# Half Hadamard sums on TensorE with sums and differences on VectorE in the first stage, a third buffer for down weight pieces, and an own place for the K2 loads

## The diff under test

In the first stage TensorE forms two half sums of 8 products for each pair of output blocks: A over the first 8 feature blocks, B over the other 8. ScalarE copies A and takes |A| and |B|, GpSimd adds |A| + |B|, which is the larger of |A + B| and |A - B|, VectorE forms A + B and A - B (the two output blocks) from the copy of A and from B in PSUM, and the maximum is taken of the sums of magnitudes. The weight pieces go through two buffers instead of three, on the SyncE queue with the token stores, and the magnitude sums and the quantisation of a chunk are dealt over its slots; `wvs` and `pw` are loaded later. In `_up` the down weight pieces have three buffers, `mx` and `diag` share one buffer, and the order of quantisation, conversion and stores is changed. In the attention each K2 load is issued as soon as the last tile that used its buffer is computed, no longer behind that tile's store.

```diff
-        wst = [sb(f"wst{i}", [128, 2048]) for i in range(3)]
+        wst = [sb(f"wst{i}", [128, 2048]) for i in range(2)]
+    MAGS = [(c, k) for c in (1, 2, 3) for k in (0, 2, 4, 8, 12, 14)] + [(4, k) for k in range(14)]
-        pm, mx, diag, rm1 = sb("npm", [128, 512]), sb("nmx", [128, 512]), sb("ndiag", [128, 512]), sb("rm1", [128, 4])
+        mx, diag, rm1 = sb("nmx", [128, 512]), sb("ndiag", [128, 512]), sb("rm1", [128, 4])
+        ebuf, absA, absB = ([sb(f"{n}{i}", [128, 512]) for i in range(2)] for n in ("neb", "naA", "naB"))
...
+                def both(j):
+                    e.wait_ge(aba, j + 1)
+                    e.wait_ge(abb, j + 1)
+                    e.tensor_tensor(absA[j % 2][:, :], absA[j % 2][:, :], absB[j % 2][:, :],
+                                    AO.add).then_inc(asum, 1)
...
+                for j in range(32):
+                    both(j)
+                    if j == 9:
+                        e.wait_ge(xnd, 12)
+                        e.dma_start(out=wvs[:, :, :].rearrange("p k c -> p (k c)"),
+                                    in_=wv[:, :], max_dma_last_dim=4096).then_inc(wvl, 16)
+                for j in range(3):
+                    value_out(j)
+                e.wait_ge(red, 28)
+                for u in range(2):
+                    e.dma_start(out=pw[u][:, :, :].rearrange("p k c -> p (k c)"),
+                                in_=wkq[u, :, :], max_dma_last_dim=4096).then_inc(pwl[u], 16)
+                value_out(3)
...
+                def magnitudes_in(j):
+                    if j < 2:
+                        e.wait_ge(xnd, 16)
+                    else:
+                        e.wait_ge(red, j - 1)
+                    e.dma_start(out=wst[j % 2][:, :], in_=wffn[j, :, :]).then_inc(wl[j % 2], 16)
+
+                def tokens_out(n):
+                    c, q = divmod(n, 4)
+                    e.wait_ge(cvd, n + 1)
+                    for h in range(2):
+                        e.dma_start(out=xq_h.rearrange("p (f t) -> p f t", f=16)[
+                                        :, 8 * h + 2 * q:8 * h + 2 * q + 2, c * 512:(c + 1) * 512],
+                                    in_=qbf[n % 2][:, 2 * h:2 * h + 2, :]).then_inc(qst[n % 2], 16)
-                for n in range(16):
-                    c, q = divmod(n, 4)
-                    e.wait_ge(cvd, n + 1)
-                    e.dma_start(out=xq_h.rearrange("p (f t) -> p f t", f=16)[
-                                    :, 4 * q:4 * q + 4, c * 512:(c + 1) * 512],
-                                in_=qbf[n % 2][:, :, :]).then_inc(qst[n % 2], 16)
+                magnitudes_in(0)
+                magnitudes_in(1)
+                j = 2
+                for c in range(1, 5):
+                    for k in range(16):
+                        if (c, k) in MAGS and j < 32:
+                            magnitudes_in(j)
+                            j += 1
+                        if k in (9, 11, 13, 15):
+                            tokens_out(4 * (c - 1) + (k - 9) // 2)
...
                     n = 16 * c + k
+                    p, h8 = divmod(k, 2)
+                    j = n // 2
                     if k == 0:
                         e.wait_ge(xe, 8 * c + 8)
-                    if n >= 4:
-                        e.wait_ge(ev, n - 3)
-                    for b in range(16):
-                        h = g["nh128b_s"] if bin(k & b).count("1") % 2 else g["h128b_s"]
-                        op = e.matmul(psH[n % 4][:, :], h[:, :], xn[:, b, c * 512:(c + 1) * 512],
-                                      start=(b == 0), stop=(b == 15))
+                    if j >= 2:
+                        if h8 == 0:
+                            e.wait_ge(eva, j - 1)
+                            e.wait_ge(aba, j - 1)
+                        else:
+                            e.wait_ge(wd, j - 1)
+                            e.wait_ge(abb, j - 1)
+                    for b in range(8):
+                        h = g["nh128b_s"] if bin(p & b).count("1") % 2 else g["h128b_s"]
+                        op = e.matmul(psH[n % 4][:, :], h[:, :], xn[:, 8 * h8 + b, c * 512:(c + 1) * 512],
+                                      start=(b == 0), stop=(b == 7))
                     op.then_inc(mm, 1)
...
-                        if c and k == 5:
+                        if c and k == 6:
                             spread_scale(c - 1)
                 for i in range(16):
                     value(i)
+                    if i == 1:
+                        turn_max(3)
                     if i == 3:
-                        turn_max(3)
-                    if i == 5:
                         spread_scale(3)
...
                 def leave(c, k):
                     n = 16 * c + k
+                    j = n // 2
                     e.wait_ge(mm, n + 1)
-                    if n >= NS:
-                        e.wait_ge(qd, (n - NS) // 4 + 1)
-                    e.copy(out=W[:, n % NS, :], in_=psH[n % 4][:, :]).then_inc(ev, 1)
+                    if k % 2 == 0:
+                        if j >= 2:
+                            e.wait_ge(wd, j - 1)
+                        e.copy(out=ebuf[j % 2][:, :], in_=psH[n % 4][:, :]).then_inc(eva, 1)
+                        if j >= 2:
+                            e.wait_ge(mxs, j - 1)
+                        e.activation(absA[j % 2][:, :], psH[n % 4][:, :], AF.Abs).then_inc(aba, 1)
+                    else:
+                        e.activation(absB[j % 2][:, :], psH[n % 4][:, :], AF.Abs).then_inc(abb, 1)
...
-                        if c and 8 <= k < 12:
-                            widen(c - 1, k - 8)
+                        if c and k in (9, 11, 13, 15):
+                            widen(c - 1, (k - 9) // 2)
...
-                    if 8 <= i < 12:
-                        widen(3, i - 8)
+                    if i in (9, 11, 13, 15):
+                        widen(3, (i - 9) // 2)
...
-                def largest(c, q):
-                    e.wait_ge(ev, 16 * c + 4 * q + 4)
-                    if q == 0:
-                        if c:
-                            e.wait_ge(mt, c)
-                        e.tensor_reduce(mx[:, :], quarter(c, q).rearrange("p t c -> p c t"), axis=AX,
-                                        op=AO.max, apply_absolute_value=True).then_inc(pmx, 1)
-                    else:
-                        e.wait_ge(pmx, 3 * c + q)
-                        dve(e, e.tensor_reduce(pm[:, :], quarter(c, q).rearrange("p t c -> p c t"), axis=AX,
-                                               op=AO.max, apply_absolute_value=True))
-                        e.tensor_tensor(mx[:, :], mx[:, :], pm[:, :], AO.max).then_inc(mxd if q == 3 else pmx, 1)
+                def butterfly(c, p):
+                    j = 8 * c + p
+                    s = (16 * c + 4 * (p // 2)) % NS + p % 2
+                    e.wait_ge(eva, j + 1)
+                    e.wait_ge(abb, j + 1)
+                    if 4 * c + p // 2 >= 6:
+                        e.wait_ge(qd, 4 * c + p // 2 - 5)
+                    e.tensor_tensor(W[:, s, :], ebuf[j % 2][:, :], psH[(2 * j + 1) % 4][:, :], AO.add)
+                    e.tensor_tensor(W[:, s + 2, :], ebuf[j % 2][:, :], psH[(2 * j + 1) % 4][:, :],
+                                    AO.subtract).then_inc(wd, 1)
...
-                def quantise(c):
-                    e.wait_ge(rep, c + 1)
-                    for q in range(4):
+                def largest(c, p):
+                    j = 8 * c + p
+                    e.wait_ge(asum, j + 1)
+                    if p == 1:
                         if c:
-                            e.wait_ge(cvd, 4 * (c - 1) + q + 1)
-                        e.tensor_tensor(qi[:, 4 * q:4 * q + 4, :], quarter(c, q),
-                                        psR[:, :].unsqueeze(1).broadcast_to([128, 4, 512]),
-                                        AO.mult).then_inc(qd, 1)
+                            e.wait_ge(mt, c)
+                        e.tensor_tensor(mx[:, :], absA[0][:, :], absA[1][:, :], AO.max).then_inc(mxs, 2)
+                    else:
+                        e.wait_ge(mxs, j)
+                        e.tensor_tensor(mx[:, :], mx[:, :], absA[j % 2][:, :], AO.max).then_inc(mxs, 1)
+
+                def quantise(c, q):
+                    if q == 0:
+                        e.wait_ge(rep, c + 1)
+                        e.wait_ge(wd, 8 * c + 8)
+                    if c:
+                        e.wait_ge(cvd, 4 * (c - 1) + q + 1)
+                    e.tensor_tensor(qi[:, 4 * q:4 * q + 4, :], quarter(c, q),
+                                    psR[:, :].unsqueeze(1).broadcast_to([128, 4, 512]),
+                                    AO.mult).then_inc(qd, 1)
...
-                        if c < 4 and k in (4, 8, 12):
-                            largest(c, k // 4 - 1)
+                        if c < 4 and k % 2:
+                            butterfly(c, k // 2)
+                        if c < 4 and k % 2 == 0 and k >= 4:
```

(140 more changed lines are left out.)

1 line of the change is left out of this document (removed).

## The computation

```python
def fwht(x):                      # Walsh-Hadamard over the last dim, over sqrt(n)
def act_quant(x, bits):           # per token: round(x * 127 / max|x|) / (127 / max|x|)
def weight_quant(w):              # scale = mean|w|; clip(round(w / scale), -1, 1) * scale
def hbitlinear(x, w, bits):
    return jnp.einsum('bsh,oh->bso', act_quant(fwht(x), bits), weight_quant(w))

def _L0_ffn_ref(hs, w_up, w_down):                # w_up 4096x2048, w_down 2048x4096
    h = hbitlinear(hs, w_up, 8)
    h = jnp.square(jax.nn.relu(h))
    return hbitlinear(h, w_down, 8)

def _L0_attn_ref(x, Wq, Wk, Wv, Wo, lq1, lq2, lk1, lk2, rms_w):   # 16 heads, 4 KV heads, D 128
    q, k, v = rope(x @ Wq), rope(x @ Wk), x @ Wv  # q and k: two halves of 128 per head
    s = softmax(causal(q_half . k_half) / sqrt(D))
    diff = softmax(causal(s[0] - lam * s[1]))
    att = rmsnorm(diff @ v) * rms_w * (1 - LAM_INIT)
    return att @ Wo

xn = _layernorm(x)
x = x + _L0_attn_ref(xn, ...) * silu(_L0_ffn_ref(xn, w_up, w_down))
```

## Baseline

| what | us |
|---|---|
| time, median of 3 runs | 2959.39 |
| time of the profiled execution | 2989.46 |
| its span, slowest core | 2987.9 |
| first projection matmul starts | 374.65 |
| first up matmul starts | 944.8 |
| PE busy (86%) | 2572.5 |
| VectorE busy (65%) | 1948.7 |
| ScalarE busy (60%) | 1786.9 |
| PE's wait for `aK` loads in the attention | 23.5 |

### Profiler output for the unedited kernel

One profiled execution on the slowest core, in us unless ns is written; L12 is line 12 of the kernel. 1 busy time (PEld: TensorE's weight loads), 2 busy tenths in 40 slices (PEclk: granted clock), 3 DMA queues, 4 the chain that ended last, 5 costly groups with the idle time before them and its releaser, 6 DMA issues. The chain is left out here.

```text
span 2987.9 us, 46799 instructions; the slowest of 8 cores (2932.7 to 2987.9 us)
## 1 busy us (share of the span) xinstructions
PE 2572.5 (86%) x13265; PEld 1229.9 (41%) x13504; DVE 1948.7 (65%) x3052; ACT 1786.9 (60%) x3051; POOL 717.2 (24%) x1186
## 2 busy tenths in 40 slices
PE   4899899999997998888898878997898658888876
PEld 2444444444443433333343334554454324444443
DVE  4488477777772447767777856654664357787664
ACT  5523244444443666556564257995798446799991
POOL 0000100000000331121111124333432255554323
PEclk9999999999998999989899989998999879999998
DMA  5556698788743563462635458979977789999876
GB/s 162 140 183 225 187 291 236 232 229 228 223 130 102 167 184 111 130 161 88 176 112 169 148 164 182 174 172 166 164 160 157 178 156 198 193 201 190 190 161 164
DMA packets 475325, 521.53 MB, mean 175 GB/s; under 512 B 340657, under 2 KB 382002, under 8 KB 455490
## 3 DMA queue, kind: packets, MB, share of 16 engines
q1 hardware_dynamic: 392338, 243.69, 34.9%
q0 software_dynamic: 82736, 274.84, 34.7%
HBM read 367.43 MB, written 102.76 MB: 157 GB/s over the span
## 5 line engine op out<-in xcount | busy, mean ns | idle before, releaser
L1582 ACT ACTIVATE eb<-psE 128x1024 bf16<-128x1024 f32 (+7 forms) x768 | 588.8, 774 | 235.7 <-PE psE L1498 229.4
L642 PE MATMUL psP<-xn,pw 128*128 128x512 bf16 x2509 | 552.4, 380 | 9.5 <-PEq L287 6.8
L910 PE MATMUL psU<-uxq,upw 128*128 128x512 bf16 x2002 | 486.6, 395 | 29.5 <-DMA uxq<-xq_h 19.7
L1526 PE MATMUL psD<-dn,aK 128*128 128x512 fp8e4 x1600 | 424.1, 388 | 23.5 <-DMA aK<-K_h 23.5
L642 PEld LDWEIGHTS psP<-xn,pw 128*128 128x128 bf16 x2560 | 251.0, 98 | 310.5 <-issue 10.0
L910 PEld LDWEIGHTS psU<-uxq,upw 128*128 128x128 fp8e4 x2048 | 205.8, 101 | 336.3 <-issue 140.1
L1591 ACT ACTIVATE P<-eb,R 128x128 bf16<-128x128 bf16 (+15 forms) x256 | 304.9, 1192 | 6.3 <-DVE eb L1636 4.3
L1494 PE MATMUL psE<-kg,qb 128*128 128x512 bf16 (+3 forms) x899 | 258.8, 348 | 57.0 <-ACT eb L1582 40.9
L1547 PE MATMUL psD<-wo,attO 128*128 128x512 bf16 x976 | 274.8, 385 | 36.8 <-DVE ogt L1676 22.1
L666 ACT COPY Xs<-psP 64x512 f32<-64x512 f32 x160 | 93.1, 582 | 284.6 <-DVE qkst L700 200.5
L1511 PE MATMUL psA<-vg,PT 128*128 128x129 bf16 x1632 | 189.5, 224 | 54.0 <-DMA PT<-P 53.8
(11 more groups left out here) (178 smaller groups left out, 4218.9 us busy)
## 6 DMA issues: line engine op xcount, KB each, us to landing
wst<-wffn POOLq DMA_DIRECT2D x32, 1024.0 KB, 7.2
w<-wffn SPq DMA_DIRECT2D x32, 1024.0 KB, 8.3
wsm<-wffn SPq DMA_DIRECT2D x32, 1024.0 KB, 8.1
upw<-w_h SPq DMA_DIRECT2D x128, 256.0 KB, 3.4
uw<-wffn POOLq DMA_DIRECT2D x128, 256.0 KB, 3.8
aK<-K_h POOLq DMA_DIRECT2D x29, 1024.0 KB, 7.9
pw<-wkq POOLq DMA_DIRECT2D x20, 1024.0 KB, 15.1
xt<-x SPq DMA_DIRECT2D x16, 1024.0 KB, 4.9
```

Of the source, the lines that this page charges most:

```text
L642: op = e.matmul(psP[n % NP][:, :], wst[u % 3][:, ec, (i // 4) * 128:(i // 4 + 1) * 128], xn[:, ec, (i % 4) * 512:(i % 4 + 1) * 512], start ...
L910: op = e.matmul(psU[n % 3][:, :], upw[n % 4][:, f, :], xq[:, f, :], start=(f == 0), stop=(f == 15))
L1526: op = e.matmul(psD[n % 2][:, :], K2[v % 2][:, k, :], un[f"dn{eh}{k // 16}"][:, k % 16, :], start=(k == 0), stop=(k == 31))
L1582: e.activation(eb[c][t % (4 - c)][:, b * 128:(b + nb) * 128], psE[c][:, 0:nb * 128], AF.Exp, scale=ISQ, accum_out=Za[:, a:a + 1]).then_inc ...
```

## Timing with the edit

New time over old: 0.962, so faster.

The changed kernel takes 2856.37 us (median of 4 runs) against 2963.3 us for the kernel before beside it: a ratio of 0.962, 95% interval 0.9593 to 0.9647. Each median takes in one execution in which cores of one die ran longer at a lower granted clock; the ratio leaves these out and compares 2848.8, 2850.77 and 2861.97 us with 2958.53, 2959.39 and 2967.2. The execution of 2861.97 us is the profiled one.

A forecast was written before the change was run, and what follows sets the result against it. PE was taken to bound the first stage after the layer norm, with DVE taking over after the change. From 2959 us, 45 (first stage), 18 (up stage) and 3 (K2 loads) come off: 2893 us, range 2860 to 2925.

The forecast's parts named there:

- the up stage: Up stage: the third buffer turns perhaps a third of PE's 51 us wait for ScalarE's squares, with some clock, into 18 us.
- the K2 loads: Attention: issuing K2 loads earlier may give 3 us of the 23.5 us that PE waits for them.
- the first stage: Before the projection: PE sheds 110 us, but DVE takes over as the bound, so the stage gains 45 to 48 us.
- the share of one third: Up stage: perhaps a third of PE's 51 us wait for ScalarE's squares is gained, with some clock 18 us.
- a way to lose 10 us: Up stage, within the 2970 us counter-case: the rearranged DVE order costs 10 us.
- the norm phase: First stage, layer norm: the in-order chain of ScalarE, sum and difference, next moments may cost 10 us.
- 137 forecast: First stage: about 137 us lie ahead of the three DVE-bound blocks.
- 266 forecast: First stage: three DVE-bound blocks of about 42 us, about 129 us together, follow the first 137 us.
- 58 us for the values with 14 magnitude sums: First stage, values: 14 magnitude sums through two buffers, about 4 us each with their loads, take 58 us.
- 3 us of tail: End of the first stage: 3 us follow the values, so the stage ends near 327 us.
- The way to the other side: Whole kernel: DVE and ScalarE waits, lower clock, no first-stage gain, up-stage order costing 10 us: 2970 us; no separate chance.

## Afterwards

### Why the prediction was right in direction and too small in size

- The sum said 2893 us (2860 to 2925); 2856.37 us was measured, 107 us less than the kernel before beside it, where 66 was forecast. The direction held, and two terms, the up stage and the K2 loads, were far too small while a third, the first stage, was too large. The main cause of the gain is the up stage: 62 of the 102 us by which the start of the last output matmul moved (2936.8 to 2834.4 us), 655.0 to 593.1 us. In it the third buffer for the down weight pieces is the larger part: alone on the kernel before it took 42.5 us from that stage (612.5 us), and with the new order in place 31 us (624.6 to 593.1).
- The step that failed most was the term of the up stage: 18 us for the third buffer, as a third of the 51 us that PE waits for ScalarE's squares, with some clock. The mechanism was right: ScalarE waited for pieces, and its squares came late to PE. But no row stood behind the share of one third, and nothing beyond PE's wait for the squares was counted. That wait fell from 50.8 to 22.9 us with the buffer alone, and to 14.2 with all of the change; all of PE's idle time in the stage went from 68 to 25 us with all of the change (37 with the buffer alone), and the granted clock of the later quarters of the stage rose from 0.93-0.97 to 0.99, with 17 us less of PE busy time for the same matmuls. A piece of 256 KB took 3.4 to 3.8 us (median of a kernel's 1024 loads) from issue to landing and ScalarE's work on one, ternary and sign, 0.71 and 0.61 us; with two buffers ScalarE waited 103 to 127 us for the 128 pieces, whatever the order, with three 8 to 17 (the cores of seven executions). By the Trainium skill, "DMA: Bandwidth & Descriptors", section "Anatomy of one DMA", a DMA issued by GpSimd takes about 2.0 us plus its bytes over 436 GB/s, an estimate of 2.6 us here; the shortest load of such a piece in the traces took 2.6 us.
- The new order of the up stage had no term in the sum, and stood only as a way to lose 10 us. It gave 24 us beside the third buffer (617.2 us with the old order, 593.1 with the new) and 30 us without it. With the old order the conversions on ScalarE waited 30 to 43 us for VectorE's quantisations and 6 to 15 us for stores; with the new one the first of these waits is gone on every core and the second is 1 to 8 us. Both stood in the trace of the kernel before, in the same list as ScalarE's wait of 127.2 us for the pieces:

```profile
ACT uK2s L986 <- DVE uK2i L1124: 30.4, 10, 9.0
...
ACT uK2s L986 <- DMA K_h<-uK2s: 10.3, 2, 8.4
```

- The kernel's list for ScalarE has these conversions ahead of later squares, so their waits hold up the squares as much as the longest one does. That they are what the order gained is read from the waits; the parts of the order were not put back one by one.
- The first stage was forecast to give 45 us and gave 28.5 (up to 33 in other executions of the same first stage). Its first half held: VectorE took over as the bound, the norm phase lost 9 us (10 forecast), the first chunk's sums and differences ended on VectorE at 137.9 us (137 forecast), and those of the three blocks behind it at 262.1 us (266 forecast). PE had ended its part of them at 249.9 us. The step that failed is the next one, 58 us for the values with 14 magnitude sums, about 4 us each, and 3 us of tail. The 14 sums took 72.6 us (262.6 to 335.2, medians of the cores) and the tail behind them 11. VectorE's magnitude sums there on core 3, in order of time, start, length, and the wait ahead:

```profile
265.84 2.27 DVE L527 TENSOR_REDUCE acc<-wst 128x1 f32<-128x2048 f32 x1
...
297.82 2.29 DVE L527 TENSOR_REDUCE acc<-wst 128x1 f32<-128x2048 f32 x1 [3.15 <-DMA wst<-wffn]
...
307.08 2.29 DVE L527 TENSOR_REDUCE acc<-wst 128x1 f32<-128x2048 f32 x1 [2.27 <-DMA wst<-wffn]
...
317.21 2.29 DVE L527 TENSOR_REDUCE acc<-wst 128x1 f32<-128x2048 f32 x1 [3.46 <-DMA wst<-wffn]
...
330.28 2.29 DVE L527 TENSOR_REDUCE acc<-wst 128x1 f32<-128x2048 f32 x1 [8.59 <-DMA wst<-wffn]
335.72 2.29 DVE L527 TENSOR_REDUCE acc<-wst 128x1 f32<-128x2048 f32 x1 [3.16 <-DMA wst<-wffn]
```

- From 265.84 to 335.72 us these sums follow each other every 5.4 us (13 steps) and not every 4, and the last two come after the value matmuls have ended. Two things lie in that. The first eleven steps take 4.7 us each: every load there was issued 0.1 us after the end of the sum two before it, which frees its buffer, and took 6.8 us (median) to land, so by an estimate from these times two buffers allow one sum in (6.8 + 0.1 + 2.3) / 2 = 4.6 us. In the kernel before, with three buffers, three pieces from 191 to 197 us landed 2.7 and 3.0 us apart (core 0), so the DMA can bring them faster. That three buffers would quicken the changed kernel's sums was not tried. The loads of the last two pieces then took 16.4 and 16.1 us to land, beside the two projection weight loads that GpSimd issued at 312.78 us:

```profile
312.78 1.59 POOL L316 DMA_DIRECT2D pw<-wkq  x2
```

- With those weights loaded earlier the last two pieces landed in 8.6 and 7.6 us (medians of the cores) and the time from the last value matmul to the projection was halved (24.3 to 12.0 us), but the Hadamard matmuls before ended 9 us later, so the stage's end hardly moved (342.2 us). That shows contention for the DMA, moved from one place to another.
- The K2 loads of the attention were given 3 of the 23.5 us that PE waited for them. PE's wait for them fell from 25.0 to 3.6 us (medians of the cores), and the stretch from the first energy matmul to the last down matmul took 628.6 us instead of 646.0; with nothing but the loads put back behind the stores it took 644.8 us. In the kernel before a load took 7.9 us (median) to land, and it was issued only behind the store of the tile that had used its buffer; the forecast gave no row for its 3 us.
- The way to the other side, in which the first stage gains nothing and the new order of the up stage costs 10 us, did not come. Its first half was there: the granted clock fell in the first stage (0.77 from 60 to 120 us), and the value matmuls took 71.5 us instead of 56.8, with gaps in which PE waited for VectorE's differences, maximum and scales (2.3, 4.0 and 6.3 us on core 3). But they still ended 13 us before the last magnitude sum had, so the stage did not wait for them.

### What to carry to other kernels

When an engine that works in program order feeds the bound engine late, add up all of its waits in that stage, DMA and other engines alike, and price their removal by the bound engine's idle time plus what a lower granted clock costs it, not by the one wait named for it. When matmuls are taken out of a stage that also moves tens of megabytes, work out the stage's bytes over its new length first; here it went from 191 GB/s in the values before to 240 GB/s after, and of the 12 us that two loads gave back where they were taken away, they cost 8 to 9 in their new place. When a buffer is taken from a stream of loads, work out the pace that is left: landing time plus the time of use, over the number of buffers.

### What was unexpected of the hardware

VectorE's maximum over two inputs in SBUF (`L580`) took 0.69 us as a rule, but 1.29 to 1.56 us in six of 24 cases on core 3, and in each a GpSimd sum (`L296`, 1.27 us) had started 0.2 to 0.5 us earlier. GpSimd's and VectorE's rows in order of time:

```profile
156.93 1.27 POOL L296 TENSOR_TENSOR naA<-naA,naB 128x512 f32<-128x512 f32 x1 [1.79 <-ACT naB L479]
157.32 1.43 DVE L580 TENSOR_TENSOR nmx<-nmx,naA 128x512 f32<-128x512 f32 x1
...
161.01 1.27 POOL L296 TENSOR_TENSOR naA<-naA,naB 128x512 f32<-128x512 f32 x1 [2.80 <-ACT naB L479]
161.46 0.68 DVE L554 TENSOR_TENSOR nW<-neb,psNH 128x512 f32<-128x512 f32 x1
```

Each of the six maxima ended 0.55 us after the GpSimd sum, as if it had been held until then. In three other cases the maximum had started first, by 0.01 to 0.26 us; it took 0.69 us, and the GpSimd sum 1.57 to 1.81 us. The difference A - B at 161.46 us, which reads one input from PSUM, took its usual 0.68 us beside the same kind of GpSimd sum. By the Trainium skill, "GPSIMD Engine Reference", section "Specifications", the two engines share their way to SBUF and contend when a VectorE instruction has two SBUF inputs; these rows agree. It cost about 5 us here (24 maxima at a mean of 886 ns instead of 691).
